# Two stacked tanh recurrences on one core: chunks of 32 time steps in place of 16

## The chip, the cores and the metric

One core of one Trainium2 chip runs the whole kernel. The time is device microseconds (us) of one execution, and a kernel's time is the median of its runs. The kernel before has 3653.77 us, median of 3 runs (3653.19 to 3654.57).

## The reference

Two recurrent layers with residual additions, each over T = 2048 steps, on B = 2 sequences with D = 512 features:

```python
def layer(x, h0, Wx, Wh, b):
    xW = einsum('ntd,dh->nth', x, Wx) + b
    def step(prev_h, xw):
        next_h = tanh(prev_h @ Wh + xw)
        return next_h, next_h
    return scan over t of step, from h0

x = x + layer(x, cond_1024, L0_Wx, L0_Wh, L0_b)
x = x + layer(x, cond_1024, L1_Wx, L1_Wh, L1_b)
```

All is fp32 in and out. Layer 1 takes as its input what layer 0 has added to x, so it can run behind layer 0, a fixed number of steps later.

## The kernel before

**Numbers as sums of two halves.** Every fp32 operand of a matmul is split into an fp16 value and its fp16 rest (HI and LO, `S = 2`). Weights are scaled by 4096 and split once, at the start. A state or an input is two groups of columns, HI and LO, and each block of weights is used twice (its HI and its LO part).

**Time in chunks.** Features lie on the 128 partitions in `M = 4` blocks. Time is cut in `C = 128` chunks of `U = 16` steps. For each layer and chunk `project(l)` fills the layer's PSUM bank `xw_bank(l)` with the input's share for all steps of the chunk: one matmul for the bias (line 381, over `M*U*B` = 128 columns), then 32 matmuls of 128x128 weights over `GROUP = U*S*B` = 64 columns (line 387). The bank of 512 columns is half used.

**A step.** `step(l, t)` on TensorE (PE) is 32 matmuls of `Wh` over 32 columns (line 405; `NW = 32`, most of them zeros), in two halves `h` of the outputs, each with its own bank. VectorE (DVE) sums the columns that belong together from the step's bank and the projection's (line 358, `z_sum`), ScalarE (ACT) takes the tanh twice, as fp16 HI into `h_part` (line 274) and as fp32 into `h_chunk` (line 276), and DVE makes the LO part (line 365). Then `h_ready[l]` lets PE begin the layer's next step.

**Order.** PE works through a first stretch of 16 steps of layer 0 alone, written out; a loop over chunks 1 to 127 in which each turn does `project(0)` of chunk c, `project(1)` of chunk c-1, and then step by step layer 0 and layer 1 in turn (layer 1 is 16 steps behind); and a last stretch with `project(1)` and 16 steps of layer 1 alone, written out. Within a turn the steps are an inner loop of `U/V` = 2 turns of `V = 8` step pairs. ACT and DVE have loops over chunks too, whose bodies have all 16 step pairs written out:

```python
with nc.Fori(1, C, engines=(PE,)) as c:
    pe.wait_ge(x_ready, x_splits(0, c));     pe.wait_ge(sum_ready[0], c * (U * H))
    project(0)
    pe.wait_ge(x_ready, x_splits(1, c - 1)); pe.wait_ge(sum_ready[1], (c - 1) * (U * H))
    project(1)
    with nc.Fori(0, U, V, engines=(PE,)) as u:
        for v in range(V):
            step(0, c * U + u + v)
            step(1, (c - 1) * U + u + v)
```

**GpSimd (POOL)** splits the inputs: `split_x0` for a whole chunk of layer 0 (lines 194 and 196), `split_x1` for four steps of layer 1's input at a time (lines 208, 201, 213; `PARTS`), after layer 0 has made these states, and `add_states` adds layer 1's states to X for the output (line 201). X stays in SBUF for the whole run. The SyncE queue loads the weights, the first two chunks of X (`FIRST`), the rest of X in one transfer of 8064 KB, and stores the output in nine pieces (`STORES`), the last of them one chunk long.

Of the kernel before, what the change touches and what calls it, by code (L numbers as in the profile page):

```python
# [5 lines left out]
def residual_rnn_pair(nc, x_t, cond_t, wx0, wh0, b0, wx1, wh1, b1, out_t):  # L6
# [8 lines left out]
    ALU = mybir.AluOpType  # L15
# [4 lines left out]
    D = wx0.shape[0]  # L20
    M = D // P
    B = cond_t.shape[1] // M
    U = 16
    CW = M * U * B
    C = x_t.shape[1] // CW
    S = 2
    HI, LO = 0, 1
# [2 lines left out]
    NW = 32  # L30
    H = 2
    V = 8
    PARTS = (slice(0, 4), slice(4, 8), slice(8, 12), slice(12, U))
    BANK = 512
    GROUP = U * S * B
    MH = M // H
# [2 lines left out]
    BPARTS = 3  # L39


    STORES = [32, 32, 32, 16, 8, 4, 2, 1, 1]
    assert sum(STORES) == C
    B_STEPS = 3 * BPARTS - 1


    W_BLOCKS = [(kind, k) for kind in ("x", "h") for k in range(M)]
    assert len(W_BLOCKS) + BPARTS < U

    wx, wh, bias = (wx0, wx1), (wh0, wh1), (b0, b1)  # L50

    with ExitStack() as ctx:
        def sb(name, shape, dt):
            return ctx.enter_context(nc.sbuf_tensor(name, shape, dt))

        def sem(name):
            return ctx.enter_context(nc.semaphore(name))

        def per_layer(make, name, *args):
            return [make(f"{name}{l}", *args) for l in L]  # L60


        X = sb("X", [P, C * CW], fp32)
# [7 lines left out]
        b_part = per_layer(sb, "b_part_", [P, P], fp16)  # L71
        b_select = sb("b_select", [P, M, U, B], fp16)
        x_part = per_layer(sb, "x_part_", [P, M, U, S, B], fp16)
        h_wide = per_layer(sb, "h_wide_", [P, M, NW], fp16)
        h_part = [h[:, :, 0:S * B].rearrange("p m (s b) -> p m s b", s=S) for h in h_wide]
        h_chunk = per_layer(sb, "h_chunk_", [P, M, U, B], fp32)
# [22 lines left out]
        x_rest_loaded = sem("x_rest_loaded")  # L99
# [11 lines left out]
        x_hi = per_layer(sem, "x_hi_")  # L111
        x_ready = sem("x_ready")
# [5 lines left out]
        h_used = per_layer(sem, "h_used_")  # L118
# [3 lines left out]
        def half(h):  # L122
            return slice(h * MH, (h + 1) * MH)
# [4 lines left out]

        def x_splits(l, c):


            if isinstance(c, int) and (l, c) == (0, 0):
                return 1
            return (1 + len(PARTS)) * c + (1 - len(PARTS), 2 + len(PARTS))[l]

        def used(c, part):

            return (c + 1) * len(PARTS) + part + 1

        block = ctx.enter_context(nc.Block())  # L140
        FIRST = 2 * CW

        @block.sync
        def _(sp):
            def load_weights(kind, l, w, loaded):

                for h in range(H):
                    sp.dma_start(w_f32[kind, l][:, half(h), :],
                                 w[l].rearrange("(k p) n -> p k n", p=P)[:, half(h), :]).then_inc(loaded[l][h], 16)

            def load_bias(l):
                for part in range(BPARTS):
                    sp.dma_start(b_f32[l][32 * part:32 * part + M, :],
                                 bias[l].rearrange("(m p) -> m p", p=P)).then_inc(b_loaded[l], 16)

            load_weights("x", 0, wx, wx_loaded)
            sp.dma_start(X[:, 0:FIRST], x_t[:, 0:FIRST]).then_inc(x_first_loaded, 16)
            sp.wait_ge(zeroed, 1)
            load_bias(0)
            sp.dma_start(cond[:, :], cond_t).then_inc(cond_loaded, 16)  # L160
            load_weights("h", 0, wh, wh_loaded)
            load_bias(1)
            load_weights("x", 1, wx, wx_loaded)
            load_weights("h", 1, wh, wh_loaded)
            sp.dma_start(X[:, FIRST:], x_t[:, FIRST:]).then_inc(x_rest_loaded, 16)
            c = 0
            for n in STORES:

                sp.wait_ge(h_used[1], used(c + n - 1, len(PARTS) - 1))
                sp.dma_start(out_t[:, c * CW:(c + n) * CW], X[:, c * CW:(c + n) * CW]).then_inc(stored, 16)  # L170
                c += n
            sp.wait_ge(stored, 16 * len(STORES))

        @block.gpsimd
        def _(pool):

            nc.gpsimd.memset(b_select[:, :, :, :], 0.0).then_inc(select_step, 1)  # L177
            for part in range(BPARTS):
                pool.wait_ge(select_step, part + 1)
                nc.gpsimd.affine_select(out=b_select[:, :, :, :], in_=b_select[:, :, :, :], compare_op=ALU.not_equal,  # L180
                                        fill=WSCALE, base=-32 * part, pattern=[[-1, M], [0, U], [0, B]],
                                        channel_multiplier=1).then_inc(select_step, 1)

            def chunk(c):
                return X[:, bass.ds(c * CW, CW)].rearrange("p (m u b) -> p m u b", m=M, u=U)

            def wait_apart(what, value):

                pool.wait_ge(what, value)
                pool.sem_inc(pool_waited, 1)  # L190

            def split_x0(c):

                nc.gpsimd.tensor_copy(x_part[0][:, :, :, HI, :], chunk(c)).then_inc(x_hi[0], 1)  # L194
                wait_apart(x_hi[0], c + 1)
                nc.gpsimd.tensor_tensor(x_part[0][:, :, :, LO, :], chunk(c), x_part[0][:, :, :, HI, :],  # L196
                                        ALU.subtract).then_inc(x_ready, 1)

            def add_states(l, c, part):
                now = PARTS[part]  # L200
                nc.gpsimd.tensor_tensor(chunk(c)[:, :, now, :], chunk(c)[:, :, now, :], h_chunk[l][:, :, now, :],  # L201
                                        ALU.add).then_inc(h_used[l], 1)

            def split_x1(c, part):

                now = PARTS[part]
                wait_apart(tanh_done[0], c * (H * U) + H * now.stop)
                nc.gpsimd.tensor_tensor(x_part[1][:, :, now, HI, :], chunk(c)[:, :, now, :], h_chunk[0][:, :, now, :],  # L208
                                        ALU.add).then_inc(x_hi[1], 1)
                add_states(0, c, part)  # L210
                wait_apart(h_used[0], used(c, part))
                wait_apart(x_hi[1], c * len(PARTS) + part + 1)
                nc.gpsimd.tensor_tensor(x_part[1][:, :, now, LO, :], chunk(c)[:, :, now, :], x_part[1][:, :, now, HI, :],  # L213
                                        ALU.subtract).then_inc(x_ready, 1)

            def turn(c, split0=True, layer0=True, layer1=True):
                if split0:
                    wait_apart(proj_done[0], c + 1)
                    split_x0(c + 1)
                if layer0:  # L220
                    if not isinstance(c, int) or c >= 1:
                        wait_apart(proj_done[1], c)
                    for part in range(len(PARTS)):
                        split_x1(c, part)
                if layer1:
                    for part, now in enumerate(PARTS):
                        wait_apart(tanh_done[1], (c - 1) * (H * U) + H * now.stop)
                        add_states(1, c - 1, part)

            for l in L:  # L230
                pool.sem_inc(h_used[l], len(PARTS))
            pool.wait_ge(x_first_loaded, 16)
            split_x0(0)


            pool.wait_ge(cond_loaded, 16)
            pool.wait_ge(zeroed, 1)
            start = cond[:, :].rearrange("p (m b) -> p m b", m=M)
            for l in L:
                nc.gpsimd.tensor_copy(h_part[l][:, :, HI, :], start).then_inc(h0_hi, 1)  # L240
            for l in L:
                pool.wait_ge(h0_hi, l + 1)
                for h in range(H):
                    nc.gpsimd.tensor_tensor(h_part[l][:, half(h), LO, :], start[:, half(h), :],
                                            h_part[l][:, half(h), HI, :], ALU.subtract).then_inc(h_ready[l], 1)

            turn(0, layer1=False)
            pool.wait_ge(x_rest_loaded, 16)
            with pool.Fori(1, C - 1) as c:
                turn(c)  # L250
            turn(C - 1, split0=False)
            turn(C, split0=False, layer0=False)
# [124 lines left out]
        def _(pe):  # L377
# [36 lines left out]
            pe.wait_ge(b_step, B_STEPS)  # L414
            pe.wait_ge(wx_ready[0], M)
            pe.wait_ge(x_ready, x_splits(0, 0))
            project(0)
            pe.wait_ge(wh_ready[0], M)
# [15 lines left out]
                        step(0, c * U + u + v)  # L434
                        step(1, (c - 1) * U + u + v)

            pe.wait_ge(x_ready, x_splits(1, C - 1) - 1)
            pe.wait_ge(sum_ready[1], (C - 1) * (U * H))
            project(1)
            for u in range(U):  # L440
# [28 lines left out]
```

## Time and profile before

| | |
|---|---|
| Median of 3 runs | 3653.77 us |
| Profiled execution, its time / its span | 3659.29 us / 3657.4 us |
| PE matmul busy | 3590.6 us, 98% |
| DVE / ACT / POOL busy | 2392.5 / 2028.1 / 596.4 us |
| Mean granted clock of TensorE | 0.993 |
| Matmuls of steps / of projections / of the bias | 131072 / 8192 / 256 |

PE is the engine for matmuls, PEld its weight loads, which overlap them; matmuls overlap each other too, so a matmul's own duration (176 ns for a step's) is much longer than the distance from its start to the next one's. A group "x1024" in a timeline is 1024 matmuls without an idle moment between them; its duration runs from the first one's start to the last one's end. "issue" as what ended an idle time means that nothing in the profile released the engine: it waited for its own sequencer.

### The profile page before, as it was taken

What the parts mean: (1) busy time and instruction counts of PE and PEld (TensorE: products, weight loads), DVE (VectorE), ACT (ScalarE), POOL (GpSimd) and SP (SyncE); (2) the same over time, 40 slices, a digit from 0 to 9 for tenths busy, and PEclk for the clock granted to TensorE, in tenths of its full rate; (3) what the DMA queues carried; (4) which work ended last, traced back from release to release, by engine and by line L of the source; (5) the groups of instructions that cost most, each with busy time, mean ns of one, the idle gap of its engine ahead of it and who ended that gap; (6) DMA issues with size and microseconds to landing.
All of it is one profiled execution on the core that took longest, in us unless ns stands there. A gap on an engine that the chain in (4) does not pass through costs nothing.

```text
span 3657.4 us, 343708 instructions
## 1 busy us (share of the span) xinstructions
PE 3590.6 (98%) x139520; PEld 3566.1 (98%) x139520; DVE 2392.5 (65%) x16422; ACT 2028.1 (55%) x16401; POOL 596.4 (16%) x2318
## 2 busy tenths in 40 slices
PE   7999999999999999999999999999999999999998
PEld 7999999999999999999999999999999999999998
DVE  6666666666666666666666666666666666666665
ACT  4555555555555555555555555555555555555554
POOL 1111111111111111111111111111111111111111
PEclk8999999999999999999999999999999999999998
DMA  3000000000000000000000000000000000000000
GB/s 140 0 0 0 0 0 0 0 0 0 23 0 0 0 0 0 0 0 0 0 23 0 0 0 0 0 0 0 0 0 23 0 0 0 0 11 0 6 3 4
DMA packets 3972, 21.26 MB, mean 6 GB/s; under 512 B 472, under 2 KB 1008, under 8 KB 3312
## 3 DMA queue, kind: packets, MB, share of 16 engines
q1 hardware_dynamic: 3952, 20.99, 1.4%
q8 instruction: 13, 0.21, 0.0%
q14 instruction: 7, 0.06, 0.0%
HBM read 12.60 MB, written 8.39 MB: 6 GB/s over the span
## 4 chain that ended last, share of the span: by engine, by line
PE 97%; issue 1%; DVE 1%; ACT 1%; DMA 0%; POOL 0%; SPq 0%; POOLq 0%; ACTq 0%
PE banks L405 90%; PE banks L387 7%; PE banks L381 1%; ACT h_wide L274 0%; ACT h_chunk L276 0%; DVE h_wide L365 0%; DVE z_sum L358 0%; DMA w_f_x<-wx 0%; DVE w_part_h L318 0%; DVE w_part_x L318 0%; POOL x_part L208 0%; DVE b_tmp L306 0%; DVE b_rest L311 0%; DVE b_part L309 0%; ACT w_part_x L261 0%
## 5 line engine op out<-in xcount | busy, mean ns | idle before, releaser
L405 PE MATMUL banks<-h_wide,w_part_h 128*128 128x32 f16 x131072 | 3333.6, 176 | 21.1 <-DVE h_wide L365 17.7
L405 PEld LDWEIGHTS banks<-h_wide,w_part_h 128*128 128x128 f16 x131072 | 3311.9, 96 | 33.1 <-DVE h_wide L365 21.1
L274 ACT ACTIVATE h_wide<-z_sum 128x4 f16<-128x4 f32 x8192 | 1623.3, 198 | 1622.9 <-DVE z_sum L358 1621.6
L365 DVE TENSOR_TENSOR h_wide<-h_chunk,h_wide 128x4 f16<-128x4 f32 x8192 | 1346.7, 164 | 938.1 <-ACT h_chunk L276 828.7
L358 DVE TENSOR_REDUCE z_sum<-banks 128x4 f32<-128x16 f32 x8192 | 1354.7, 172 | 320.0 <-PE banks L405 307.7
L276 ACT ACTIVATE h_chunk<-z_sum 128x4 f32<-128x4 f32 x8192 | 1553.1, 190 | 0.0
L208 POOL TENSOR_TENSOR x_part<-X,h_chunk 128x32 f16<-128x32 f32 x512 | 130.3, 254 | 2776.8 <-ACT h_chunk L276 2776.8
L387 PE MATMUL banks<-x_part,w_part_x 128*128 128x64 f16 x8192 | 269.6, 194 | 0.0
L201 POOL TENSOR_TENSOR X<-X,h_chunk 128x32 f32 (+1 forms) x1024 | 258.1, 252 | 40.0 <-ACT h_chunk L276 25.5
L387 PEld LDWEIGHTS banks<-x_part,w_part_x 128*128 128x128 f16 x8192 | 261.0, 98 | 0.0
L213 POOL TENSOR_TENSOR x_part<-X,x_part 128x32 f16<-128x32 f16 (+1 forms) x512 | 129.5, 253 | 173.3 <-POOL X L201 173.1
L381 PE MATMUL banks<-b_select,b_part 128*128 128x128 f16 x256 | 57.6, 225 | 42.8 <-issue 31.8
L381 PEld LDWEIGHTS banks<-b_select,b_part 128*128 128x128 f16 x256 | 24.9, 97 | 55.2 <-issue 53.7
L196 POOL TENSOR_TENSOR x_part<-X,x_part 128x128 f16<-128x128 f16 (+1 forms) x128 | 58.9, 460 | 23.8 <-POOL x_part L194 23.8
L194 POOL CAST x_part<-X 128x128 f16 (+1 forms) x128 | 37.4, 292 | 44.1 <-issue 37.8
L318 DVE SCALAR_TENSOR_TENSOR w_part_x<-w_f_x,w_part_x 128x512 f16<-128x512 f32 x8 | 5.6, 720 | 3.5 <-ACT w_part_x L261 3.4
L261 ACT ACTIVATE w_part_x<-w_f_x 128x512 f16<-128x512 f32 x8 | 4.8, 617 | 2.4 <-DMA w_f_x<-wx 2.4
L261 ACT ACTIVATE w_part_h<-w_f_h 128x512 f16<-128x512 f32 x8 | 4.7, 617 | 0.9 <-DMA w_f_h<-wh 0.9
L318 DVE SCALAR_TENSOR_TENSOR w_part_h<-w_f_h,w_part_h 128x512 f16<-128x512 f32 x8 | 5.2, 685 | 0.0
L180 POOL TENSOR_SCALAR_AFFINE_SELECT b_select<-b_select 128x128 f16<-128x128 f16 x3 | 2.2, 730 | 0.5 <-POOL b_select L177 0.2
L261 ACT ACT_TABLE_LOAD x1 | 1.3, 1283 | 0.7 <-PEq L461 0.7
L309 DVE COPY b_part<-b_tmp 4x128 f16<-4x128 f16 x6 | 1.1, 189 | 0.2
(14 smaller groups left out, 5.5 us busy)
## 6 DMA issues: line engine op xcount, KB each, us to landing
X<-x_t SPq DMA_DIRECT2D x1, 8064.0 KB, 27.8
out_t<-X SPq DMA_DIRECT2D x3, 2048.0 KB, 7.6
w_f_x<-wx SPq DMA_DIRECT2D x4, 512.0 KB, 4.4
w_f_h<-wh SPq DMA_DIRECT2D x4, 512.0 KB, 5.7
out_t<-X SPq DMA_DIRECT2D x1, 1024.0 KB, 4.4
out_t<-X SPq DMA_DIRECT2D x1, 512.0 KB, 2.8
out_t<-X SPq DMA_DIRECT2D x1, 256.0 KB, 2.0
X<-x_t SPq DMA_DIRECT2D x1, 128.0 KB, 4.2
```

The source lines that it names most:

```text
L194: nc.gpsimd.tensor_copy(x_part[0][:, :, :, HI, :], chunk(c)).then_inc(x_hi[0], 1)
L196: nc.gpsimd.tensor_tensor(x_part[0][:, :, :, LO, :], chunk(c), x_part[0][:, :, :, HI, :], ALU.subtract).then_inc(x_ready, 1)
L201: nc.gpsimd.tensor_tensor(chunk(c)[:, :, now, :], chunk(c)[:, :, now, :], h_chunk[l][:, :, now, :], ALU.add).then_inc(h_used[l], 1)
L208: nc.gpsimd.tensor_tensor(x_part[1][:, :, now, HI, :], chunk(c)[:, :, now, :], h_chunk[0][:, :, now, :], ALU.add).then_inc(x_hi[1], 1)
L213: nc.gpsimd.tensor_tensor(x_part[1][:, :, now, LO, :], chunk(c)[:, :, now, :], x_part[1][:, :, now, HI, :], ALU.subtract).then_inc(x_ready, 1)
L274: nc.scalar.activation(h_part[l][:, half(h), HI, :], z_sum[l][:, half(h), :], ACT.Tanh, scale=1.0 / WSCALE)
L276: nc.scalar.activation(h_chunk[l][:, half(h), u, :], z_sum[l][:, half(h), :], ACT.Tanh, scale=1.0 / WSCALE).then_inc(tanh_done[l], 1)
L358: nc.vector.tensor_reduce(z_sum[l][:, half(h), :], z_terms(l, h, u), AX.XY, ALU.add).then_inc(sum_ready[l], 1)
L365: nc.vector.tensor_tensor(h_part[l][:, half(h), LO, :], h_chunk[l][:, half(h), u, :], h_part[l][:, half(h), HI, :], ALU.subtract).then_inc ...
L381: last = nc.tensor.matmul(into.rearrange("p (m u s b) -> p m u s b", m=M, u=U, s=S)[:, :, :, HI, :], b_part[l][:, :], b_select[:, :, :, :] ...
L387: last = nc.tensor.matmul(banks[:, xw_at(l, m):xw_at(l, m) + GROUP], w_part["x", l][:, k, w, m * P:(m + 1) * P], x_part[l][:, k, :, :, :]. ...
L405: last = nc.tensor.matmul(banks[:, at:at + NW], w_part["h", l][:, k, w, (h * MH + m) * P:(h * MH + m + 1) * P], h_wide[l][:, k, :], start= ...
```

## The change

`U` becomes 32, so `C` is 64. A projection's matmul now runs over `GROUP` = 128 columns, and the bias's over 256; the four groups of a projection fill the bank's 512 columns. The inner loop has four turns of the same eight step pairs. Layer 1 is 32 steps behind layer 0; the written-out stretches at the start and at the end have 32 steps each. X keeps its layout in blocks of 16 steps (`BU`), so `split_x0` does each of its two operations for two blocks. `PARTS` has eight parts of four steps. The first load of X is as long as before (32 steps); POOL now waits for the rest of X ahead of its turn 0. `STORES` has eight pieces, the last one chunk of 32 steps.

```diff
-    U = 16
+    BU = 16
+    BW = M * BU * B
+    U = 32
-    PARTS = (slice(0, 4), slice(4, 8), slice(8, 12), slice(12, U))
+    PARTS = tuple(slice(u, u + 4) for u in range(0, U, 4))
-    STORES = [32, 32, 32, 16, 8, 4, 2, 1, 1]
+    STORES = [16, 16, 16, 8, 4, 2, 1, 1]
...
-        FIRST = 2 * CW
+        FIRST = CW
...
             def split_x0(c):
-                nc.gpsimd.tensor_copy(x_part[0][:, :, :, HI, :], chunk(c)).then_inc(x_hi[0], 1)
-                wait_apart(x_hi[0], c + 1)
-                nc.gpsimd.tensor_tensor(x_part[0][:, :, :, LO, :], chunk(c), x_part[0][:, :, :, HI, :],
-                                        ALU.subtract).then_inc(x_ready, 1)
+                for u in range(0, U, BU):
+                    block = slice(u, u + BU)
+                    nc.gpsimd.tensor_copy(x_part[0][:, :, block, HI, :], x_steps(c, u, BU)).then_inc(x_hi[0], 1)
+                for u in range(0, U, BU):
+                    block = slice(u, u + BU)
+                    wait_apart(x_hi[0], c * (U // BU) + u // BU + 1)
+                    nc.gpsimd.tensor_tensor(x_part[0][:, :, block, LO, :], x_steps(c, u, BU),
+                                            x_part[0][:, :, block, HI, :], ALU.subtract).then_inc(x_ready, 1)
...
+            pool.wait_ge(x_rest_loaded, 16)
             turn(0, layer1=False)
-            pool.wait_ge(x_rest_loaded, 16)
             with pool.Fori(1, C - 1) as c:
                 turn(c)
```

## Rows read from the trace of the kernel before

**Rows 1.** The page: busy times, the chain that ended last, and the costliest group.
```profile
PE 3590.6 (98%) x139520; PEld 3566.1 (98%) x139520; DVE 2392.5 (65%) x16422; ACT 2028.1 (55%) x16401; POOL 596.4 (16%) x2318
...
PE 97%; issue 1%; DVE 1%; ACT 1%; DMA 0%; POOL 0%; SPq 0%; POOLq 0%; ACTq 0%
...
L405 PE MATMUL banks<-h_wide,w_part_h 128*128 128x32 f16 x131072 | 3333.6, 176 | 21.1 <-DVE h_wide L365 17.7
```
**Rows 2.** Timeline of PE over one loop turn, mid-run: start, duration, work, idle before.
```profile
1795.05 25.98 PE L405 MATMUL banks<-h_wide,w_part_h 128*128 128x32 f16 x1024
1821.25 0.23 PE L381 MATMUL banks<-b_select,b_part 128*128 128x128 f16 x1 [0.22 <-issue]
1821.31 1.10 PE L387 MATMUL banks<-x_part,w_part_x 128*128 128x64 f16 x32
1822.24 0.22 PE L381 MATMUL banks<-b_select,b_part 128*128 128x128 f16 x1
...
1823.24 0.93 PE L405 MATMUL banks<-h_wide,w_part_h 128*128 128x32 f16 x31
```
**Rows 3.** Waits, whole run: who waited for whom, us in total, times, longest.
```profile
PE banks L381 <- issue: 31.8, 126, 0.3
...
PE banks L381 <- POOL x_part L213: 1.0, 1, 1.0
```
**Rows 4.** Windows, PE alone: stretch, length, busy (matmuls touched), clock, DMA.
```profile
1797.00:1807.00 10.00, 10.00 (x406) 1.00 0.00 0
...
1808.00:1808.05 0.05, 0.05 (x4) 1.00 0.00 0
...
1808.20:1808.25 0.05, 0.05 (x9) 1.00 0.00 0
```
**Rows 5.** Timeline of PE in the last stretch, then its clock window.
```profile
3638.75 1.03 PE L405 MATMUL banks<-h_wide,w_part_h 128*128 128x32 f16 x32 [0.59 <-DVE h_wide L365]
...
3653.46 1.03 PE L405 MATMUL banks<-h_wide,w_part_h 128*128 128x32 f16 x32 [0.59 <-DVE h_wide L365]
...
3638.75:3653.46 14.71, 9.31 (x289) 0.50 0.01 3
```
**Rows 6.** Timeline at the start: POOL's split, then PE's first projection, steps, a late instruction.
```profile
6.50 0.72 POOL L196 TENSOR_TENSOR x_part<-X,x_part 128x128 f16<-128x128 f32 x1 [0.18 <-POOL x_part L194]
...
9.77 0.26 PE L381 MATMUL banks<-b_select,b_part 128*128 128x128 f16 x1 [9.77 <-DVE b_part L309]
...
12.25 1.04 PE L405 MATMUL banks<-h_wide,w_part_h 128*128 128x32 f16 x32 [0.52 <-DVE w_part_h L318]
...
28.84 0.26 PE L405 MATMUL banks<-h_wide,w_part_h 128*128 128x32 f16 x3 [0.94 <-issue]
```
**Rows 7.** Timeline of PE where the loop begins, then clock windows.
```profile
39.63 0.29 PE L381 MATMUL banks<-b_select,b_part 128*128 128x128 f16 x1 [0.27 <-DVE z_sum L358]
39.71 1.92 PE L387 MATMUL banks<-x_part,w_part_x 128*128 128x64 f16 x32
41.43 0.29 PE L381 MATMUL banks<-b_select,b_part 128*128 128x128 f16 x1
...
43.25 0.93 PE L405 MATMUL banks<-h_wide,w_part_h 128*128 128x32 f16 x28
...
40.00:44.00 4.00, 4.00 (x92) 0.50 0.02 4
44.00:54.00 10.00, 8.91 (x352) 1.00 0.02 4
```
**Rows 8.** Timeline of all engines: ACT's first work after the projections of rows 2.
```profile
1824.24 0.21 ACT L274 ACTIVATE h_wide<-z_sum 128x4 f16<-128x4 f32 x1 [2.63 <-DVE z_sum L358]
```
**Rows 9.** Instruction transfers by queue, 0 to 90 us; then all transfers, 100 to 900 us.
```profile
q8 instruction: 9, 0.15, 0.7%
q14 instruction: 5, 0.04, 0.1%
...
DMA packets 0, 0.00 MB, mean 0 GB/s; under 512 B 0, under 2 KB 0, under 8 KB 0
```

More of the change, by code:

```diff
@@ L129, in x_splits @@
         def x_splits(l, c):
+            per = U // BU
             if isinstance(c, int) and (l, c) == (0, 0):
-                return 1
-            return (1 + len(PARTS)) * c + (1 - len(PARTS), 2 + len(PARTS))[l]
+                return per
+            return (per + len(PARTS)) * c + (per - len(PARTS), 2 * per + len(PARTS))[l]
         def used(c, part):
@@ L182, in _, with x_steps @@
                                         channel_multiplier=1).then_inc(select_step, 1)
-            def chunk(c):
-                return X[:, bass.ds(c * CW, CW)].rearrange("p (m u b) -> p m u b", m=M, u=U)
+            def x_steps(c, u, n):
+                block = X[:, bass.ds(c * CW + u // BU * BW, BW)].rearrange("p (m u b) -> p m u b", m=M, u=BU)
+                return block[:, :, u % BU:u % BU + n, :]
             def wait_apart(what, value):
@@ L192, in split_x0 @@
             def split_x0(c):
-                nc.gpsimd.tensor_copy(x_part[0][:, :, :, HI, :], chunk(c)).then_inc(x_hi[0], 1)
-                wait_apart(x_hi[0], c + 1)
-                nc.gpsimd.tensor_tensor(x_part[0][:, :, :, LO, :], chunk(c), x_part[0][:, :, :, HI, :],
-                                        ALU.subtract).then_inc(x_ready, 1)
+                for u in range(0, U, BU):
[6 more added lines that the diff above has]
+                                            x_part[0][:, :, block, HI, :], ALU.subtract).then_inc(x_ready, 1)
             def add_states(l, c, part):
                 now = PARTS[part]
-                nc.gpsimd.tensor_tensor(chunk(c)[:, :, now, :], chunk(c)[:, :, now, :], h_chunk[l][:, :, now, :],
-                                        ALU.add).then_inc(h_used[l], 1)
+                x = x_steps(c, now.start, now.stop - now.start)
+                nc.gpsimd.tensor_tensor(x, x, h_chunk[l][:, :, now, :], ALU.add).then_inc(h_used[l], 1)
             def split_x1(c, part):
@@ L207, in split_x1 @@
                 wait_apart(tanh_done[0], c * (H * U) + H * now.stop)
-                nc.gpsimd.tensor_tensor(x_part[1][:, :, now, HI, :], chunk(c)[:, :, now, :], h_chunk[0][:, :, now, :],
+                nc.gpsimd.tensor_tensor(x_part[1][:, :, now, HI, :], x_steps(c, now.start, now.stop - now.start), h_chunk[0][:, :, now, :],
                                         ALU.add).then_inc(x_hi[1], 1)
@@ L212, in split_x1 @@
                 wait_apart(x_hi[1], c * len(PARTS) + part + 1)
-                nc.gpsimd.tensor_tensor(x_part[1][:, :, now, LO, :], chunk(c)[:, :, now, :], x_part[1][:, :, now, HI, :],
+                nc.gpsimd.tensor_tensor(x_part[1][:, :, now, LO, :], x_steps(c, now.start, now.stop - now.start), x_part[1][:, :, now, HI, :],
                                         ALU.subtract).then_inc(x_ready, 1)
@@ L435, in _ @@
                         step(1, (c - 1) * U + u + v)
-            pe.wait_ge(x_ready, x_splits(1, C - 1) - 1)
+            pe.wait_ge(x_ready, x_splits(1, C - 1) - U // BU)
             pe.wait_ge(sum_ready[1], (C - 1) * (U * H))
```

## The prediction

> **What bounds the kernel now.** I read the page first. PE is busy 98% of the span and is 97% of the chain that ended last, nearly all of it in the matmuls of the steps [rows 1]. A busy share alone would not prove a bound, as matmuls overlap, so the next view is the timeline of PE over one turn of the loop [rows 2]. The 1024 matmuls of 16 step pairs run from 1795.05 without an idle moment, then 0.22 us pass with nothing released ("issue"), then both projections, then the steps again. No DVE, ACT or POOL work is waited for. So in the loop each thing costs what PE needs to issue it, and only PE's own work has to be counted. The period is 1823.24 - 1795.05 = 28.19 us.
>
> The prices inside it. *A step's matmul:* a stretch of 10 us touches 406 matmuls [rows 4], each 176 ns long [rows 1], so starts are (10.00 + 0.176)/406 = 25.06 ns apart, 1.604 us for a pair of steps. *The inner loop's turn:* at that pace a window of 0.05 us touches (0.05 + 0.176)/0.02506 = 9 matmuls. Halfway through the 1024 six windows in a row, from 1807.90 on, touch 7, 5, 4, 4, 5 and 7, and then it is 9 again (one of the 4s and the next 9 stand in the rows) [rows 4]. That is 22 fewer, and each matmul is touched by (0.176 + 0.05)/0.05 = 4.5 windows, so some 4.9 starts are missing: 0.12 us, too short to show as idle. *The outer loop's turn:* the idle time ahead of the bias matmul is 31.8 us for 126 turns [rows 3], 0.252 us each. From the last start that is 0.252 + 0.176 = 0.428 us, of which 0.025 is the matmul's due: 0.403 us. *A pair of projections:* 1821.25 to 1823.24, 1.99 us, and 32 matmuls of 64 columns take 1822.24 - 1821.31 = 0.93 us, 29.1 ns each [rows 2].
>
> **The change, part by part** (minus is time saved).
>
> *Columns.* Half as many projection matmuls, twice the columns. The trace has no 32 in a row with 128 columns. Both ends: twice the present price is 58.1 ns, bare columns at 2.4 GHz 53.3. The bias matmul has 128 columns, a weight load behind it, and its successor starts 0.06 us later [rows 2]. At half clock 32 matmuls of 64 columns take 41.43 - 39.71 = 1.72 us, 53.7 ns each, which is the columns at 1.2 GHz [rows 7]; so a column costs 0.417 ns at full clock, and I take 29.1 + 64 x 0.417 = 55.8 ns. A projection is then 0.06 + 0.053 (bias) + 32 x 0.0558 = 1.90 us against 0.995. On the path are 255 before (127 pairs and the last; the first one is below) and 127 after: 127 x 1.90 - 255 x 0.995 = -12.4 us. By the ends of the price this is -3 to -22.
>
> The Trainium skill, page "TensorE: Matmul & The Clock Gate", section "Back-to-back issue gap", says that a real stream of weight loads and matmuls sustains about 81 ns at 128 columns, and about 56 only in isolation. By 81 ns this term would be near +90 us. The trace leans to the isolated figure, with 0.06 us behind the one 128-column matmul it has.
>
> *Loop turns.* 64 fewer outer turns: -64 x 0.403 = -25.8. Inner back-edges: before 127 (one per chunk), after 63 x 3 = 189, so 62 more at 0.12: +7.4. This is the step I am least sure of: an inner turn among four might cost nothing (0) or as much as an outer one (+25.0).
>
> *Layer 1 later.* 16 pairs of steps become 16 steps of layer 0 alone and 16 of layer 1 alone. The pairs: -16 x 1.604 = -25.7. A step alone has nothing to hide its chain (matmuls, sum, tanh, LO part) behind: nine of them run from 3638.75 to 3653.46, 1.634 us each, with PE at half clock [rows 5]. So a step alone costs more than a pair: +32 x 1.634 = +52.3. Net +26.6; this pays back most of what the loop saves.
>
> *Start.* The first projection began at 9.77 and the first step at 12.25, when DVE had the weights [rows 6]; so some of the projection was covered. At half clock the new one takes 256/1.2 ns + 32 x 107 ns = 3.63 us and ends at 13.40: +1.15. POOL's split for the first projection ended at 7.22 [rows 6]; two more operations, neither longer than that row's 0.72 us, end by 8.7, before PE wants them: 0. The wait for the rest of X now holds up POOL's turn 0. Queued behind it are split_x0 of chunk 1 and all of split_x1; PE wants the first of them only after 32 steps of layer 0, near 66 us, ACT reads nothing of it in its first chunk: 0.
>
> *Loop entry.* The first pair of projections ran at half clock, 39.63 to 43.25, and the clock rose at about 44 [rows 7]. With longer projections the same 4.4 us of half clock are all columns: they lose 2.2 us in place of 3.62 - 1.99 = 1.63. +0.5.
>
> *POOL, DVE, ACT.* The same operations per step with the same shapes; POOL is busy 16% [rows 1] and PE waited for it once ahead of a projection, 1.0 us [rows 3]: ahead of the last one, where no projection of layer 0 covers the split; that stays. Layer 1's split of the last four steps had one projection of 0.995 us and a step of layer 1 for cover, now 1.90 and that step. ACT's idle time around the projections grows from 2.63 us [rows 8]. The last store is twice as long, +0.2.
>
> Sum: -12.4 - 25.8 + 7.4 + 26.6 + 1.15 + 0.5 + 0.2 = **-2.4 us**. Against the profiled execution's 3659.29 us this is 3656.9. The median of the runs is 5.5 us below that execution, so 3653.8 - 2.4 = **3651.4 us**: no change that this kernel's measurement tells, which takes about 0.2%, 7.3 us.
>
> **Rivals.**
>
> *A, the loop bodies no longer stay loaded (slower).* ACT's and DVE's bodies double. Instruction transfers stop once the loop has been gone through, and none is made from 100 to 900 us [rows 9], so today's bodies stay. If the doubled ones don't, each of 62 turns fetches again. ACT then has its idle 2.63 us plus 2 x 0.905 more for the projections, 4.4 us, to hide it; it decides once a block comes later than that, or falls inside the body, where only a fraction of a step is spare. Late instructions cost PE 0.94 us once [rows 6]. One such stop per turn: 62 x 0.94 = +58, 3710 us. Against it: code ahead in a straight line is fetched mostly unseen, and PE's body, with over 1000 weight loads and matmuls per inner turn, stays loaded. Chance 0.08. The Trainium skill, page "Runtime: NRT & Kernel Launch", section "Instruction fetch mechanics", says that a taken branch to a page outside a small window forces a fetch, and gives most engines room for 512 instructions. An estimate from that page with ACT's 128 activations a turn doubled to 256 plus their waits comes near that room; the trace shows only that today's size stays.
>
> *B, the turn of the inner loop costs as much as that of the outer (slower).* Then the loops save 25.8 - 25.0 = 0.8 in place of 18.4: 3669. For it: the two are the same kind of instruction. Against it: rows 4 show 4.9 starts missing and rows 3 0.4 us. Chance 0.08.
>
> *C, weight loads don't overlap with many columns (slower).* At 32 columns 25.06 ns less 13.3 of columns leaves 11.7 for the load; in sequence, 128 columns would take 65.0 ns, +9.2 x 32 x 127 = +37: 3689. Against it: by the same rule 64 columns would take 38.4 ns, and they take 29.1. Chance 0.03.
>
> *D, the extra alone steps and the loops are cheaper (faster).* If the inner turn is free when it repeats (-7.4) and the late instructions at the start, which then meet an idle queue, vanish with the half clock behind them (some -3), the time is about 3641. Chance 0.18; nothing in the rows speaks for a free turn.
>
> *E, the forecast,* 0.63.
>
> **How the numbers follow.** The prediction is E's. Its own range is 3646 to 3660. B and D on either side give 3641 and 3669, which leaves A, C and tails out, so the range is 3640 to 3670. Faster by over 0.2% (below 3646.5): D and little of E, 0.18. Slower (above 3661): A, B, C and a little of E, 0.20. Same: 0.62.
>
> **What would show it.** In the timeline after: groups of 32 matmuls of line 387 whose first and next group's first are 1.79 us apart; loop periods near 32 x 1.604 + 3 x 0.12 + 0.40 + 3.80 = 55.9 us; about 62 to 63 idle times by issue ahead of line 381 of 0.25 us; three thin places like that of rows 4 within the 2048; steps alone at 1.63 us, 32 at each end, the loop beginning near 66 us. Wrong would be: instruction transfers in mid-run (A), short idle times inside the 2048 (B), a pair of projections over 4 us (C), or a wait of PE on POOL at line 381 in every turn, which the sum has at nothing.

## The result and the profile after

The changed kernel takes 3675.38 us, median of 4 runs (3674.26 to 3676.53); the kernel before 3653.76 us (3653.19 to 3654.57). The ratio is 1.0058, 95% interval 1.0043 to 1.0073: 21.6 us slower, where 2.4 us faster, a tie, was forecast. The time is outside the range. The profiled execution took 3674.47 us with a span of 3672.6 us.

Timeline of PE in the changed kernel, over one turn of the loop and at both ends (start, duration, work, idle before):

```profile
13.66 1.06 PE L413 MATMUL banks<-h_wide,w_part_h 128*128 128x32 f16 x32
...
67.36 0.39 PE L389 MATMUL banks<-b_select,b_part 128*128 128x256 f16 x1 [0.27 <-DVE z_sum L366]
...
1814.81 0.28 PE L389 MATMUL banks<-b_select,b_part 128*128 128x256 f16 x1 [0.22 <-issue]
1814.93 1.95 PE L395 MATMUL banks<-x_part,w_part_x 128*128 128x128 f16 x32
1816.71 0.27 PE L389 MATMUL banks<-b_select,b_part 128*128 128x256 f16 x1
...
1818.61 52.23 PE L413 MATMUL banks<-h_wide,w_part_h 128*128 128x32 f16 x2048
1871.10 0.28 PE L389 MATMUL banks<-b_select,b_part 128*128 128x256 f16 x1 [0.27 <-issue]
...
3616.00 0.28 PE L389 MATMUL banks<-b_select,b_part 128*128 128x256 f16 x1 [1.00 <-POOL x_part L221]
...
3658.68 1.03 PE L413 MATMUL banks<-h_wide,w_part_h 128*128 128x32 f16 x32 [0.65 <-DVE h_wide L373]
...
3668.47 1.04 PE L413 MATMUL banks<-h_wide,w_part_h 128*128 128x32 f16 x32 [0.59 <-DVE h_wide L373]
```

These answer to [rows 2, 5 to 7]. A pair of projections takes 1818.61 - 1814.81 = 3.80 us, as forecast. Six steps alone run from 3658.68 to 3668.47, 1.632 us each, as forecast. But the period of the loop is 1871.10 - 1814.81 = 56.29 us, where 55.9 was forecast. Now the span in three stretches, cut at the first matmul of the loop and at the last projection:

| stretch | before | after | change | forecast |
|---|---|---|---|---|
| to the loop's first matmul | 39.63 | 67.36 | +27.7 | +27.3 |
| loop | 3588.5 | 3548.6 | -39.9 | -57.0 |
| last projection to the end | 29.3 | 56.6 | +27.3 | +27.3 |

Both ends cost what the forecast said, and the loop gives 17 us less. (By the medians the miss is 24 us; experiment e1 shows where most of the other 7 come from.)

The page of the changed kernel, queue by queue (packets, MB, share), then all transfers from 100 to 900 us, a stretch without loads or stores, which had none before [rows 9]:

```profile
q14 instruction: 632, 5.18, 0.5%
...
DMA packets 142, 1.16 MB, mean 1 GB/s; under 512 B 0, under 2 KB 0, under 8 KB 0
```

142 transfers in 800 us are 10 per turn, of 5.18 MB/632 = 8 KB each. These are instructions, and they go on to the end of the run. What they do to PE is seen inside the 2048 matmuls. Timeline of ACT and then of DVE at two places of that turn:

```profile
1840.06 0.19 ACT L282 ACTIVATE h_wide<-z_sum 128x4 f16<-128x4 f32 x1
1840.27 0.21 ACT L284 ACTIVATE h_chunk<-z_sum 128x4 f32<-128x4 f32 x1
...
1841.80 0.19 ACT L282 ACTIVATE h_wide<-z_sum 128x4 f16<-128x4 f32 x1
1841.89 0.19 ACT L284 ACTIVATE h_chunk<-z_sum 128x4 f32<-128x4 f32 x1
...
1841.93 0.35 DVE L373 TENSOR_TENSOR h_wide<-h_chunk,h_wide 128x4 f16<-128x4 f32 x2 [0.22 <-ACT h_chunk L284]
...
1843.73 0.23 DVE L373 TENSOR_TENSOR h_wide<-h_chunk,h_wide 128x4 f16<-128x4 f32 x2 [0.41 <-ACT h_chunk L284]
```

The second tanh follows the first by 0.09 us in a usual step (1841.80 to 1841.89) and by 0.21 us at 1840.06. DVE begins the LO part after 0.22 us of idle time in a usual step, and after 0.41 us at 1843.73. Neither has a reason in the data: what the late operation waited for had ended on time. And 0.2 us behind DVE's late start PE thins out (windows of 0.05 us on PE: length, busy and matmuls touched, clock, DMA; then windows of 2 us: an undisturbed one, one behind ACT's late place, one behind DVE's):

```profile
1843.70:1843.75 0.05, 0.05 (x9) 1.00 0.00 0
...
1843.90:1843.95 0.05, 0.01 (x2) 1.00 0.00 0
...
1844.10:1844.15 0.05, 0.05 (x8) 1.00 0.00 0
...
1835.00:1837.00 2.00, 2.00 (x87) 1.00 0.00 0
1839.90:1841.90 2.00, 2.00 (x81) 1.00 0.01 4
1842.70:1844.70 2.00, 1.97 (x79) 1.00 0.02 4
```

From 1843.70 on ten windows touch 9, 7, 5, 3, 2, 2, 4, 6, 8 and then again 9 matmuls, so 35 are missing; by the forecast's 4.5 windows for each, that is 7 to 8 starts, 0.19 us. Behind ACT's late place the window of 2 us touches 6 fewer than the 87 of an undisturbed one; the matmul at 1840.73 starts 0.13 us behind the one before it, 0.1 us more than its due. The timeline shows none of it, because a stop is idle time only beyond a matmul's own 0.176 us. Both stops stand at the same matmuls of each turn, about 0.3 us per turn together.

### The profile page after: what moved, and what is told of

Its sections match the earlier page's. It is cut to its first block, busy times and chain, and to the rows that moved or that the text cites. A ratio compares the mean times of both kernels' runs of the same rounds, so it can differ in the third digit from the quotient of the medians.

```text
span 3672.6 us, 333955 instructions
## 1 busy us (share of the span) xinstructions
PE 3601.0 (98%) x135296; PEld 3564.6 (97%) x135296; DVE 2376.5 (65%) x16422; ACT 2036.6 (55%) x16401; POOL 587.7 (16%) x2318
## 3 DMA queue, kind: packets, MB, share of 16 engines
q14 instruction: 632, 5.18, 0.5%
## 4 chain that ended last, share of the span: by engine, by line
PE 91%; ACT 4%; DVE 3%; issue 2%; DMA 0%; POOL 0%; ACTq 0%; SPq 0%; POOLq 0%
PE banks L413 84%; PE banks L395 6%; ACT h_chunk L284 2%; ACT h_wide L282 2%; DVE h_wide L373 2%; DVE z_sum L366 1%; PE banks L389 1%; DMA w_f_x<-wx 0%; DVE w_part_x L326 0%; DVE b_tmp L314 0%; ACTq L281 0%; DVE b_part L317 0%; ACT w_part_x L269 0%; DVE b_rest L319 0%; POOL x_part L216 0%
## 5 line engine op out<-in xcount | busy, mean ns | idle before, releaser
L366 DVE TENSOR_REDUCE z_sum<-banks 128x4 f32<-128x16 f32 x8192 | 1339.5, 171 | 319.6 <-PE banks L413 300.9
L395 PE MATMUL banks<-x_part,w_part_x 128*128 128x128 f16 x4096 | 248.7, 220 | 0.0
L395 PEld LDWEIGHTS banks<-x_part,w_part_x 128*128 128x128 f16 x4096 | 241.9, 98 | 1.6
L389 PE MATMUL banks<-b_select,b_part 128*128 128x256 f16 x128 | 35.6, 278 | 25.8 <-issue 14.5
L389 PEld LDWEIGHTS banks<-b_select,b_part 128*128 128x128 f16 x128 | 12.4, 97 | 32.1 <-issue 30.6
```

Source lines behind the costliest of these rows:

```text
L366: nc.vector.tensor_reduce(z_sum[l][:, half(h), :], z_terms(l, h, u), AX.XY, ALU.add).then_inc(sum_ready[l], 1)
L389: last = nc.tensor.matmul(into.rearrange("p (m u s b) -> p m u s b", m=M, u=U, s=S)[:, :, :, HI, :], b_part[l][:, :], b_select[:, :, :, :] ...
L395: last = nc.tensor.matmul(banks[:, xw_at(l, m):xw_at(l, m) + GROUP], w_part["x", l][:, k, w, m * P:(m + 1) * P], x_part[l][:, k, :, :, :]. ...
```

## The experiments

Theory F: ACT's and DVE's loop bodies, twice as long, no longer stay loaded and are fetched in every turn; where a block of freshly fetched code begins, the engine issues late by 0.1 to 0.2 us, and PE has no such time to spare. Rival P: the missing time is PE's own, from its inner loop or the longer projections. In the trace a turn of ACT's body has 402 instructions (202 before) and one of DVE's 323 (163 before).

**e1, the kernel before again.**

> The kernel before, unchanged, for a second profile: its first profiled execution took 3659.3 us, 5.5 us more than its median of 3653.8 us. Every theory expects 3653.8 us; if this profile is near 3654 us, the 5.5 us were of that one execution, and its loop periods (28.22 us in the first profile) show whether they lie in the loop.

3653.98 us, ratio 0.9998 (0.9989 to 1.0008). The profiled execution took 3654.41 us, its span is 3652.5 us. So 5 us of the first profile were of that execution. Part of them is in the wait ahead of the first projection of each turn (waits, whole run), 29.3 us against 31.8 [rows 3]:

```profile
PE banks L381 <- issue: 29.3, 126, 0.3
```

Against this profile the changed kernel's span is 3672.6 - 3652.5 = 20.1 us longer, near the 21.6 of the medians, and the loop's miss is some 22 us.

**e2, the bodies doubled without the change.**

```diff
-            with act.Fori(1, C) as c:
-                for u in range(U):
-                    step(0, c, u)
-                    step(1, c - 1, u)
+            turn(1)
+            with act.Fori(2, C, 2) as c:
+                turn(c)
+                turn(c + 1)
...
-            with dve.Fori(1, C) as c:
-                steps((l, c - l, u) for u in range(U) for l in L)
+            steps((l, 1 - l, u) for u in range(U) for l in L)
+            with dve.Fori(2, C, 2) as c:
+                steps((l, c + more - l, u) for more in range(2) for u in range(U) for l in L)
```

> Chunks of 16 steps as before, but the loop bodies of ACT and DVE hold two chunks (the first chunk of the loop written out ahead); PE and POOL as before. Theory F (the doubled bodies of ACT and DVE do not stay loaded, are fetched in every turn, and ACT or DVE issue late where a block of code ends, about 0.3 us of PE per turn of 32 steps): instruction transfers all through the run, about 10 for each 56 us, short stops inside the 1024 matmuls, 63 x 0.3 = 19 us, so 3673 us, 3664 to 3680. Rival P (the missing time is PE's own, from the four turns of its inner loop or the longer projections): 3654 us, as PE's program is the same as before. Transfers but no loss of time would refute F too.

3669.70 us, ratio 1.0040 (1.0026 to 1.0055): 15.3 us slower, with PE's program untouched. So ACT or DVE can cost PE that much. Transfers from 100 to 900 us:

```profile
DMA packets 71, 0.58 MB, mean 1 GB/s; under 512 B 0, under 2 KB 0, under 8 KB 0
```

Five per turn of 56 us, half of what F expected. One of the two bodies still stays. The chain that ended last, over both halves of a turn of ACT and DVE, and then the timeline of ACT at a late place of the first half:

```profile
1802.17 26.05 PE banks L411 x1024
...
1830.63 25.80 PE banks L411 x1024
```
```profile
1803.88 0.21 ACT L274 ACTIVATE h_wide<-z_sum 128x4 f16<-128x4 f32 x1 [0.37 <-DVE z_sum L363]
...
1804.69 0.21 ACT L274 ACTIVATE h_wide<-z_sum 128x4 f16<-128x4 f32 x1 [0.31 <-DVE z_sum L363]
```

The whole loss lies in one half: 26.05 us, where this view has 25.82 for the kernel before; the other half takes 25.80. Two of the turn's transfers fall in the first of these halves and three in the second. The lost time is lost at four places, and at each of them layer 1's tanh waits for POOL as well as for DVE, and the trace has one of the two waits as an instruction of its own on ACT. The tanh behind it comes 0.06 us late: 0.37 us of idle time in place of 0.31. The loops of the kernel before and of the changed kernel have no such instruction, the second half here has none, and four times 0.06 us in 63 turns are 15 us. So the loss that F forecast came from something else that the doubling brought in; that it fell into F's range was luck. Fetching one body cost PE nothing here, which speaks against F as I had put it: not every fetched body makes its engine late. That only one body is fetched again suggests a limit that DVE's 323 instructions can meet and ACT's, 370 here, cannot. Where a body stands against the borders of the blocks should then matter, which e4 tries.

**e3, ACT's body cut by an inner loop.** (Addresses and wait values in registers.)

```diff
+            with act.Fori(1, C) as c:
+                with act.Fori(0, U // W) as q:
+                    for v in range(W):
...
+                                act.wait_ge(sum_ready[l], halves(c - l, q * W + v, h))
...
+                                    h_chunk[l][:, half(h), bass.ds(q * W + v, 1), :].rearrange("p m u b -> p m (u b)"),
```

> The changed kernel with ACT's loop body cut to 8 step pairs in an inner loop of four turns (its addresses and wait values are then computed in registers, one operation ahead of each tanh). Theory F: ACT's part of the transfers goes (about 5 of 10 in each turn), and with it the stop near matmul 871 of each 2048 (0.09 us) and the thin place at 191 (0.03): 62 x 0.12 = 7 us, 3668 us; register operations on ACT could take some of it back. Rival P: 3675 us.

3810.72 us, ratio 1.0425 (1.0407 to 1.0442). The transfers halved (page):

```profile
q14 instruction: 320, 2.62, 0.2%
```

But it is 135 us slower than the changed kernel, which I put down to the register operation that now stands ahead of each tanh, in place of every second one, so this run says nothing on F's price.

**e4, DVE's body moved by 40 instructions.**

```diff
+            for _ in range(40):
+                dve.sem_inc(pad, 1)
             with dve.Fori(1, C) as c:
                 steps((l, c - l, u) for u in range(U) for l in L)
```

> The changed kernel with 40 semaphore operations ahead of DVE's loop, which move its body of some 323 instructions against the borders of the 8 KB blocks, so that it touches three blocks in place of four. Theory F with room for four blocks (three of the body and the next one): DVE's transfers in mid-run stop, and with them the stop near matmul 991 of each 2048 (0.19 us): 62 x 0.2 = 12 us less, 3663 us. F with less room: transfers go on, and the stops move to other places, 3670 to 3680 us. Rival P: 3675 us with the stop where it was.

3660.95 us, ratio 1.0018 (1.0008 to 1.0028) to the kernel before on its chip: 6.5 us above it in place of 21.6. Forty semaphore operations that run once win 14 us or more. Transfers from 100 to 900 us, then the turn on PE, then windows of 2 us behind ACT's late place and where DVE's was:

```profile
DMA packets 74, 0.61 MB, mean 1 GB/s; under 512 B 0, under 2 KB 0, under 8 KB 0
```
```profile
1812.81 52.06 PE L416 MATMUL banks<-h_wide,w_part_h 128*128 128x32 f16 x2048
```
```profile
1833.95:1835.95 2.00, 2.00 (x81) 1.00 0.01 4
1836.65:1838.65 2.00, 2.00 (x87) 1.00 0.00 0
```

Half of the transfers are gone, DVE's, and with them DVE's stop; ACT's stop is left, and so are its transfers. A block of 8 KB holds 128 instructions: the transfers that went start 8.5, 29.6 and 50.2 us behind the turn's first projection in the changed kernel, 21 us or 26 steps of a layer apart, and such a step is five instructions on DVE. So a shift by 40 puts a border ahead of the same operation of a step, eight steps earlier. It costs nothing there: a border alone does not make DVE late, it takes a block fetched anew. Nor does every such border: of the three in the changed kernel's body one made DVE late. The Trainium skill, page "Runtime: NRT & Kernel Launch", section "Instruction fetch mechanics", gives most engines room for 512 instructions, in blocks of 16 KiB, and says that a taken branch out of what is loaded forces a fetch. The blocks of ACT and DVE are 8 KB here, and bodies of 402 and 323 instructions were fetched in every turn. The room of 512 agrees with the runs only if it is four of these blocks and one of them is that ahead of the running one: then 323 instructions fit when they touch three blocks and not when they touch four. That fits e4 and e6, and is worked out from them, not tested by itself.

**e6, the control: moved by 96.**

```diff
-            for _ in range(40):
+            for _ in range(96):
```

> Control for e4: the same shift with 96 semaphore operations in place of 40. DVE's body then touches four blocks again. Theory F: some 630 transfers on the instruction queue as in the changed kernel, DVE's late places moved by some 11 steps of a layer against those of the changed kernel, 3670 to 3680 us or, where they fall beside idle time, down to 3664 us. If the semaphore operations themselves had gained the time (another rival): 3661 us with few transfers.

3683.74 us, ratio 1.0071 (1.0056 to 1.0087), beside e8, the changed kernel itself on the same chip, with 3682.46 us. Transfers from 100 to 900 us, and DVE's late place, now 1.4 us ahead of the next turn's first projection at 1821.40:

```profile
DMA packets 144, 1.19 MB, mean 1 GB/s; under 512 B 0, under 2 KB 0, under 8 KB 0
```
```profile
1819.99 0.24 DVE L373 TENSOR_TENSOR h_wide<-h_chunk,h_wide 128x4 f16<-128x4 f32 x2 [0.41 <-ACT h_chunk L284]
```

The transfers are back, and so is the whole loss. The late place moved to the end of the turn, some 32 steps of a layer on, not the 11 that I had expected. These 32 steps are 160 instructions, two blocks of 128 less the 96: it is another border, and it stands ahead of the same operation of a step as the one that cost before. The semaphore operations themselves gain nothing.

**e8, the changed kernel again.**

> The changed kernel once more on the chip of e5 and e6: 3675 us, 632 transfers on the instruction queue, stops near matmuls 871 and 991 of each 2048.

Ratio 1.0067 (1.0052 to 1.0083). On this chip the kernel before took 3658.75 us, so times of e5 to e8 are compared with that.

**e5, both bodies made to fit.** ACT's body was cut (one register operation per step of a layer, after its tanhs; 340 instructions per turn in the trace, where 323 were meant) and moved by 55, with e4's shift of DVE.

```diff
+                    for h in range(H):
+                        act.wait_ge(sum_ready[l], now_due[h])
...
+                    if n + 1 < len(order):
+                        due = counts(n + 1, *order[n + 1][1:])
```

> The changed kernel with DVE's body shifted as in e4 and ACT's body shortened from 402 to some 323 instructions (the wait values of a step come from one register operation in place of two or more) and shifted by 55 semaphore operations, so that it too touches three blocks. Theory F: no instruction transfers in mid-run, the stop near matmul 871 of each 2048 gone, 62 x 0.12 = 7 us less than e4's 3661: 3653.5 us (3650 to 3657), which is the sum of the forecast without the refetching, 3651.4, within 3. If F is only half the story: no transfers, yet 3660 us or more.

3718.42 us, ratio 1.0166 (1.0152 to 1.0179). No transfers in mid-run (page), as F has it:

```profile
q14 instruction: 12, 0.10, 0.0%
```

And yet 36 us more than e8. The 2048 matmuls take 52.92 us (timeline of PE), with two thin places in every four step pairs, where ACT has a wait for POOL:

```profile
1783.43 52.92 PE L438 MATMUL banks<-h_wide,w_part_h 128*128 128x32 f16 x2048
```

At the 16 waits for POOL in a turn ACT has a wait as an instruction of its own here, as at the four in e2, and the tanh behind it is 0.06 us late (0.37 us of ACT's idle time in place of 0.31). That is 0.96 us per turn, and the 2048 matmuls take 0.96 us longer than in e9. So my way of shortening the body had this price, larger than what it was to save, and e9 was made to leave ACT's code as it was before the change.

**e7, the price of an inner turn.**

```diff
-    V = 8
+    V = 4
```

> The kernel before with inner loops of four turns of 4 step pairs on PE, in place of two of 8; nothing else. It prices the inner loop's turn by itself: 127 x 2 = 254 turns more. The forecast's price of 0.12 us: +30 us, 3684 us. The rival with the price of the outer turn (0.40): +102 us, 3756 us. A free turn: 3654 us.

3678.74 us, ratio 1.0057 (1.0041 to 1.0072): +20 us for 254 more turns, 0.08 us each. The rival of the forecast with 0.40 us is out. Less than 0.12 comes out because the wait ahead of the first projection fell too, from 29.3 to 27.5 us for its 126 times (waits of PE), and the rest of the difference I can't name:

```profile
PE banks L381 <- issue: 27.5, 126, 0.2
```

**e9, ACT with its old body.** ACT loops over groups of 16 steps, `h_chunk` is a ring of 16 steps, POOL adds layer 1's states after each part, and DVE is moved as in e4.

```diff
-            with act.Fori(1, C) as c:
-                for u in range(U):
-                    step(0, c, u)
-                    step(1, c - 1, u)
+            with act.Fori(2, 2 * C) as g:
+                for u in range(BU):
+                    step(0, g, u)
+                    step(1, g - 2, u)
...
-                    for part in range(len(PARTS)):
-                        split_x1(c, part)
-                if layer1:
-                    for part, now in enumerate(PARTS):
-                        wait_apart(tanh_done[1], (c - 1) * (H * U) + H * now.stop)
-                        add_states(1, c - 1, part)
+                for part, now in enumerate(PARTS):
+                    if layer0:
+                        split_x1(c, part)
+                    if layer1:
+                        wait_apart(tanh_done[1], (c - 1) * (H * U) + H * now.stop)
+                        add_states(1, c - 1, part)
```

> The changed kernel with ACT's loop over groups of 16 steps again (its body is then as long as before the change): h_chunk is a ring of 16 steps, POOL adds layer 1's states after each part in place of at the turn's end, and DVE's body is shifted as in e4. Theory F: no instruction transfers in mid-run, no stops but the inner loop's turns in the 2048 matmuls, loop periods of 55.9 us, and the forecast's sum without its miss, 2 us below the kernel before to 2 above it: 0.9994 to 1.0006 of it. The rival that e5 left open (part of the loss is not from fetching): 5 us or more above it.

3659.18 us against 3656.51 on its chip, ratio 1.0010 (1.0001 to 1.0019): 2.7 us above the kernel before, where the change as it was made is 21.6 above it. The page, the turn on PE, and windows of 2 us where ACT's and DVE's late places were:

```profile
q14 instruction: 11, 0.09, 0.0%
```
```profile
1809.69 51.96 PE L418 MATMUL banks<-h_wide,w_part_h 128*128 128x32 f16 x2048
1861.88 0.28 PE L394 MATMUL banks<-b_select,b_part 128*128 128x256 f16 x1 [0.22 <-issue]
```
```profile
1830.90:1832.90 2.00, 2.00 (x87) 1.00 0.00 0
1833.40:1835.40 2.00, 2.00 (x87) 1.00 0.00 0
```

The transfers are gone, both stops are gone, the matmuls take 51.96 us, and some 19 of the 21.6 us are back. PE's program is the changed kernel's, so rival P is out for these 19 us. What is left is within the range of the forecast but some 5 us above its value (3 to 9 by the interval), above what I had expected of e9 and below what the rival there asked for. Most of it is one more stop: the 1857th matmul of each 2048 starts some 0.065 us late (at 1856.69 in this turn), 4 us over the run. The changed kernel and e4 do not have it; ACT and DVE are on time there, and its cause I don't know.

**e10 and e11, PE's idle time filled in the written-out stretches.**

```diff
+            def fill():
+                for n in range(18):
+                    nc.tensor.matmul(spare[:, 0:NW], b_part[0][:, :], b_select[:, 0, 0:NW // B, :],
+                                     start=True, stop=True, skip_group_check=True)
```

> e9 with 18 matmuls of 32 columns into an unused PSUM bank after each step of the written-out stretches, in PE's idle time there, to keep TensorE at full clock. A step alone took 1.634 us at half clock and 1.56 to 1.57 at full clock in the first steps of the last stretch: some 60 steps, 4 us less than e9. If the fill delays the next step or leaves the clock at half: as e9 or slower.

> The kernel before with the same fill in its two written-out stretches: some 28 steps at 0.07 us, 2 us less than the kernel before, at the edge of what can be measured.

3661.72 us (ratio 1.0016, 1.0007 to 1.0025) and 3661.99 us (1.0015, 1.0006 to 1.0024): e10 is 2.5 us slower than e9, and e11 5.5 us slower than the kernel before. Both were to be faster. Yet the clock did rise. The last stretch of e10 and of e9, windows on PE alone:

```profile
3610.00:3650.00 40.00, 35.88 (x1273) 1.00 0.02 4
```
```profile
3620.00:3640.00 20.00, 12.52 (x385) 0.50 0.01 3
```

and its steps come some 1.58 us apart (four from 3631.38 to 3637.70); the stretch is 1.6 us shorter than e9's. The first stretch ate the gain: the loop began at 71.80 in place of 65.86 us, with two long stops of PE for its own instructions (waits of PE in e10). The code of the stretch is longer and is fetched while X is loaded; that this is the reason is argued, not tested:

```profile
PE spare L411 <- issue: 4.7, 2, 3.8
...
PE banks L425 <- issue: 4.1, 3, 3.1
```

No version here beats the kernel before.

## Why the prediction was wrong

**The step that failed** is the one headed "POOL, DVE, ACT": the same operations per step with the same shapes, at no cost. What is doubled there is not the work but the code of a loop's turn. Both bodies (402 and 323 instructions) were fetched in every turn and made ACT late by 0.12 us at one place of it and DVE by 0.19 us at another. e4 (DVE's body made to stay, nothing else) won back 14 us or more and DVE's stop went, e6 lost them again, and e9 won back some 19, with both stops gone. e2's loss of 15 us has another cause; one body was fetched there too, at no cost, so the fetching costs only where the late place falls badly. This is rival A, to which I gave 0.08. Its mechanism was described, its price not: I set one stop of 0.94 us per turn, 58 us; shown are about 0.3 us per turn. I counted on the idle time around the projections to hide the fetching, and most of it is hidden; what is not stands inside the body, where the forecast itself said that only a fraction of a step is spare. The evidence against A, that PE's much longer body stays loaded, held for PE alone. The room of 512 instructions that stood beside it did not decide it either: both bodies are below it and were fetched.

**Columns: right.** A pair of projections takes 3.80 us: 1816.71 - 1814.93 = 1.78 us for 32 matmuls of 128 columns is 55.6 ns each, with a weight load for each. The 81 ns that the Trainium skill, page "TensorE: Matmul & The Clock Gate", section "Back-to-back issue gap", states for such a stream do not show here. So rival C is out too.

**Loop turns: nearly right.** The outer turn's idle time is 0.23 us in both kernels (14.5 us for 62 times after, 29.3 for 126 in e1), with the 0.151 of the last matmul 0.385 us in place of 0.403, 1 us less saved. The inner turn at 0.12 us is what the trace shows at each; e7 gives 0.08 net. Rival B is out.

**Layer 1 later, start, loop entry, last store: right,** as a sum. The two ends grew by 27.7 and 27.3 us, where 27.3 each was forecast. The first step began at 13.66, forecast 13.40, as the bias was ready 0.3 us later. At the loop's entry the first pair of projections took 72.04 - 67.36 = 4.68 us, so half clock cost 0.9 us there, where 2.2 was forecast. Part of D, steps alone at full clock, is to be had only with the fill of e10, and not for a gain.

**From the profile to the median:** the sum was made against a profile that was 5.5 us above its kernel's median, and e1 shows this as chance of that execution, in part in its loop. The saving of the loop turns was read from it and came out a little too large.

**Open:** why e9 has its stop at the 1857th matmul, why only one refetched border of three made an engine late, and the difference of e7 to its forecast. ACT's part of the fetching was not changed alone: 0.1 us per turn, 6 us, is its stop's size in the trace, near e4's rest of 6.5 us above the kernel before, but e9, where it is gone, also changed POOL's order.

## What to carry to other kernels

When a change lengthens a written-out loop body, count the instructions of each engine's body, not only PE's, and look for instruction transfers in mid-run: none before and some after can be a cost, even where every engine seems to have time. Look then for the place in the turn where an engine is late, as other things come with longer code: e2's whole loss was four semaphore waits that had become instructions of their own. Where a body just fits, its place in memory decides, and a few idle instructions ahead of the loop can be worth more than the edit (14 us in e4). In a loop that one engine paces without idle time, 0.1 us late on a helper engine can be 0.1 us lost, and it shows only as a thin place in short windows.

## What the runs showed of the hardware

- ACT's and DVE's code comes in 8 KB transfers (5.18 MB in 632), PE's in 16 KB on a queue of its own (0.34 MB in 21; e11, in which PE's code alone is longer, has 17 there, and the kernel before 13). For a DVE body of 323 instructions five blocks are fetched per turn or none, as it stands (changed kernel and e6, e4).
- A border between blocks costs nothing while the block is loaded (e4); where blocks are fetched in every turn, DVE began 0.19 us late at one place of a turn and ACT 0.12 us, and at the other borders neither did. In e2 five blocks per turn were fetched and PE lost nothing by it.
- A semaphore wait on ACT as an instruction of its own ahead of a tanh made it 0.06 us late (e2: 4 per 56 us, 15 us in all; e5: 16 per turn, 0.96 us).
- With a register operation ahead of each tanh on ACT in place of every second one, the run was 135 us longer (e3), though ACT is busy 57% of it.
- 18 small matmuls in each idle stretch of PE brought its clock from 0.50 to 1.00 in the last stretch and its steps from 1.632 to some 1.58 us (e10).
